# Expert steps in a fixed pattern of three scan pairs: two with gate and up products, one with down products

## The edit

A tile now takes exactly 12 pairs, from pair 16 + 12 i on: of every three pairs, two have a step's gate and up products each, and the third has none. The down products of a step are turns of kind "out" of their own: those of steps k and k + 1 (k even) stand together in the third pair, five pairs after step k. The next tile's rows turn stands in such a third pair, and the scan's own products (conv, delta, b, c, down) go to the next pair that has no step and no rows turn. The smaller works of ScalarE, GpSimd and SyncE for the next chunk (`WORK_AFTER`) are counted from the pairs of the conv and delta products. The eviction and the scatter of a tile's result follow its last "out" turn by one and two pairs. All 39 tiles, the four empty ones too, are in the pattern, so that the last ends some 28 pairs before the end.

```diff
@@ -25,7 +25,6 @@
 BATCHES = BLOCKS // BATCH
 EARLY = 8
 TR = 4
-LAG = 3
 H_RING, P_RING, B_RING, D_RING = 8, 8, 2, 4
 SETS = 4
 YH_RING = 6
@@ -37,64 +36,64 @@
 
 MOE_FIRST = 16
 PLACED_AT = 6
-MOE_LIVE, LIVE_TILES = 484, 35
-
-WORK_AT = dict(tanh=15, sigmoid=16, silu=17, right=18, exp=22, ln=23, less=24, sum=25, round=30, low=31, store=33, stack=37)
+TILE_PAIRS = 12
+
+WORK_AFTER = dict(tanh=("conv", 1), sigmoid=("conv", 2), silu=("conv", 3), right=("conv", 4), exp=("delta", 2), ln=("delta", 3),
+                  less=("delta", 4), sum=("delta", 5), round=("delta", 10), low=("delta", 11), store=("delta", 13),
+                  stack=("delta", 17))
 WORK_PARTS = dict(sum=4)
-PRODUCT_AT = {14: "conv", 20: "delta", 23: "b", 26: "c"}
-DOWN_AT = {6: 0, 8: 1}
 BIAS_AT = 61
 
 
-def expert_turns():
-
-    turns = [("rows", 0, 0)]
+def turns_by_pair():
+
+    by_pair = [[] for _ in range(PAIR_COUNT + 1)]
+    by_pair[MOE_FIRST - 1].append(("rows", 0, 0))
     for i in range(TILES):
+        first = MOE_FIRST + TILE_PAIRS * i
         for k in range(KS):
-            if k == TR and i + 1 < TILES:
-                turns.append(("rows", i + 1, 0))
-            turns.append(("step", i, k))
-    return turns
-
-
-def turns_by_pair():
-
-
-    experts, done, by_pair = expert_turns(), 0, []
-    live = LIVE_TILES * (KS + 1)
-    for s in range(PAIR_COUNT):
-        c, at, here = s // PAIRS, s % PAIRS, []
-        if at in PRODUCT_AT and c + 1 < NC:
-            here.append((PRODUCT_AT[at], c + 1, 0))
-        elif at in DOWN_AT and c > 0:
-            here.append(("down", c - 1, DOWN_AT[at]))
-        if s < MOE_LIVE:
-            due, most = (s - MOE_FIRST + 1) * live // (MOE_LIVE - MOE_FIRST), 1
-        else:
-            due, most = live + (s - MOE_LIVE + 1) * (len(experts) - live) // (PAIR_COUNT - MOE_LIVE), 2
-        while done < due and len(here) < most:
-            here.append(experts[done])
-            done += 1
-        by_pair.append(here)
-    by_pair.append(experts[done:] + [("down", NC - 1, 0), ("down", NC - 1, 1)])
+            by_pair[first + 3 * (k // 2) + k % 2].append(("step", i, k))
+            by_pair[first + 3 * (k // 2) + 5].append(("out", i, k))
+        if i + 1 < TILES:
+            by_pair[first + 8].append(("rows", i + 1, 0))
+
+    def next_free(s):
+
+        return next(p for p in range(s, PAIR_COUNT) if all(kind == "out" for kind, i, k in by_pair[p]))
+
+    for c in range(NC):
+        if c > 0:
+            at = PAIRS * c + 6
+            for h in range(2):
+                at = next_free(at)
+                by_pair[at].append(("down", c - 1, h))
+        if c + 1 < NC:
+            at = PAIRS * c + 14
+            for kind, apart in (("conv", 6), ("delta", 3), ("b", 3), ("c", 0)):
+                at = next_free(at)
+                by_pair[at].append((kind, c + 1, 0))
+                at += apart
+    by_pair[PAIR_COUNT] = [("down", NC - 1, 0), ("down", NC - 1, 1)]
     return by_pair
 
 
 BY_PAIR = turns_by_pair()
-
-
-TURNS = [t for here in BY_PAIR for t in here]
+PAIR_OF = {t: s for s, here in enumerate(BY_PAIR) for t in here}
+TURNS = [t for here in BY_PAIR for t in here if t[0] != "out"]
 NUMBER = {t: i for i, t in enumerate(TURNS)}
 
 
-def work_at(s):
-
-    c, at, here = s // PAIRS + 1, s % PAIRS, []
-    if c < NC:
-        for name, first in WORK_AT.items():
-            if 0 <= at - first < WORK_PARTS.get(name, 1):
-                here.append((name, c, at - first))
-    return here
+def work_by_pair():
+
+    work = [[] for _ in range(PAIR_COUNT)]
+    for c in range(1, NC):
+        for name, (kind, after) in WORK_AFTER.items():
+            for r in range(WORK_PARTS.get(name, 1)):
+                work[PAIR_OF[(kind, c, 0)] + after + r].append((name, c, r))
+    return work
+
+
+WORK = work_by_pair()
 
 
 def mamba_and_experts(nc, x, gam, bet, w_up, b_up, conv_w, conv_b, w_dl, b_dl, w_b2, w_c2, a_log,
@@ -325,7 +324,7 @@
             load_stack(0)
             for s in range(PAIR_COUNT):
                 c, at = s // PAIRS, s % PAIRS
-                for name, cc, r in work_at(s):
+                for name, cc, r in WORK[s]:
                     if name == "store":
                         store_parts(cc)
                     elif name == "stack":
@@ -344,9 +343,6 @@
                     sp.wait_ge(s_red, QUADS * (NC - 1) + 1)
                     for c in range(NC):
                         sp.dma_start(x_again[c], x[0, cols(c), :].rearrange("(n p) c -> p n c", p=P)).then_inc(s_again, 16)
-            for turn, i, k in BY_PAIR[PAIR_COUNT]:
-                if turn == "step" and k == 0:
-                    load_weights(i)
 
             sp.wait_ge(s_gated, NC)
             sp.wait_ge(s_carry, NC * QUADS)
@@ -430,6 +426,12 @@
                     pool.indirect_dma_start(results, bass.IndirectOffsetOnAxis(dest[:, SH * i + s:SH * i + s + 1], 0),
                                             o_sb[:, s, :], None).then_inc(s_res, 16)
 
+            def after_outs(here):
+
+                for turn, i, k in here:
+                    if turn == "out" and k == KS - 1:
+                        scatter_results(i)
+
             def after_turns(here):
 
                 for turn, i, k in here:
@@ -437,8 +439,6 @@
                         gather_rows(i + 1)
                     elif turn == "step":
                         hidden(i, k)
-                        if k == LAG and i:
-                            scatter_results(i - 1)
 
             def silu_of_left(c):
 
@@ -487,13 +487,15 @@
                 if s:
                     state_by_c(s - 1)
                     after_turns(BY_PAIR[s - 1])
+                if s > 1:
+                    after_outs(BY_PAIR[s - 2])
                 for b in batches_at(s):
                     values_of_halves(b)
                 if s == MOE_FIRST - 4:
                     pool.wait_ge(s_placed, 5)
                     pool.wait_ge(s_xst, 16 * 4)
                     gather_rows(0)
-                for name, c, r in work_at(s):
+                for name, c, r in WORK[s]:
                     if name == "silu":
                         silu_of_left(c)
                     elif name == "right":
@@ -505,9 +507,6 @@
                 if s % PAIRS == BIAS_AT:
                     bias_rows(s // PAIRS)
             state_by_c(PAIR_COUNT - 1)
-            after_turns(BY_PAIR[PAIR_COUNT - 1])
-            after_turns(BY_PAIR[PAIR_COUNT])
-            scatter_results(TILES - 1)
 
             for c in range(NC):
                 k = c % SETS
@@ -669,8 +668,12 @@
                         evict_c(i)
                     elif turn == "step":
                         tanh_and_up(i, k)
-                        if k == LAG - 1 and i:
-                            evict_out(i - 1)
+
+            def outs(here):
+
+                for turn, i, k in here:
+                    if turn == "out" and k == KS - 1:
+                        evict_out(i)
 
             scale_rows(0)
             scale_rows(1)
@@ -722,10 +725,10 @@
                         high_part(c)
                 if s % 4 == 1 and s >= 5:
                     save_carry((s - 5) // 4)
+                if s:
+                    outs(BY_PAIR[s - 1])
                 turns(BY_PAIR[s])
             save_carry(PAIR_COUNT // 4 - 1)
-            turns(BY_PAIR[PAIR_COUNT])
-            evict_out(TILES - 1)
 
             for c in range(NC):
                 act.wait_ge(s_f, c + 1)
@@ -975,12 +978,13 @@
                 c, at = s // PAIRS, s % PAIRS
                 if c and at == 5:
                     gate_chunk(c - 1)
-                if c and at - 2 in DOWN_AT:
-                    add_rows(c - 1, DOWN_AT[at - 2])
+                if s:
+                    for turn, t, h in BY_PAIR[s - 1]:
+                        if turn == "down":
+                            add_rows(t, h)
             scan(PAIR_COUNT - 1)
             gates(BY_PAIR[PAIR_COUNT - 1])
             gate_chunk(NC - 1)
-            gates(BY_PAIR[PAIR_COUNT])
             for h in range(2):
                 add_rows(NC - 1, h)
             v.wait_ge(s_add, 2 * NC)
@@ -1207,8 +1211,9 @@
 
                 for turn in here:
                     kind, t, k = turn
-                    if kind == "step" and KS * t + k >= LAG:
-                        expert_out(KS * t + k - LAG)
+                    if kind == "out":
+                        expert_out(KS * t + k)
+                        continue
                     bank_free(NUMBER[turn])
                     if kind == "rows":
                         transpose_rows(t)
@@ -1234,8 +1239,6 @@
                 turns(BY_PAIR[s])
             reduce_quad(PAIR_COUNT // 4 - 1)
             turns(BY_PAIR[PAIR_COUNT])
-            for k in range(KS * TILES - LAG, KS * TILES):
-                expert_out(k)
 
 
 # ---- launch: one core; the host only lays the arrays out ----
```

## What the kernel has to compute

```python
x = layernorm(x)                                   # 4096 rows of 256, "xn"
# s: a Mamba block: layer norm, x @ W_up, depthwise conv of 3, silu, then the selective scan over
# 4096 positions for 128 channels x 64 states:
#    h = exp(delta * A) * h + (delta * u) * B_t ;  y = sum over states of h * C_t  (+ u * D)
#    s = xn + (y * silu(right)) @ W_down + b_down
# g: silu of a mixture of 8 experts, top 2 by router logits, softmax weights:
#    eo = (silu(xn @ w1[e]) * (xn @ w3[e])) @ w2[e] ,  hidden size 1024
out = x_in + s * g
```

## The kernel as it stood

| | before |
|---|---|
| time, median of 3 | 1514.64 us |
| the profiled execution: time, span | 1516.97 us, 1515.0 us |
| TensorE busy | 1263.9 us (83%) |
| VectorE busy | 1199.2 us (79%) |
| GpSimd busy | 1121.9 us (74%) |
| ScalarE busy | 749.4 us (49%) |
| tenths of TensorE busy, 40 slices | 5847789989898999999999999987989799897720 |
| granted TensorE clock, 40 slices | 7578999999999999999999999999999999996555 |

### One profiled run, no edit

How to read it: one execution, slowest core, us unless ns; L and a number is a source line. 1 busy time by engine, 2 the same in 40 slices (tenths; PEclk the granted TensorE clock), 3 DMA queues, 4 the chain that set the end, 5 groups by cost and what they waited for, 6 DMA issues and landing times. The chain is left out here.

```text
span 1515.0 us, 21600 instructions
## 1 busy us (share of the span) xinstructions
PE 1263.9 (83%) x5800; PEld 915.9 (60%) x5800; DVE 1199.2 (79%) x1618; ACT 749.4 (49%) x1613; POOL 1121.9 (74%) x1090
## 2 busy tenths in 40 slices
PE   5847789989898999999999999987989799897720
PEld 5635357767676666666766667665767566675410
DVE  6746678978798788978887898777887688797738
ACT  1443564547454745456454655464546355355511
POOL 0265387879888787879887878787877778789853
PEclk7578999999999999999999999999999999996555
DMA  7012435446544564565374456335633554563336
GB/s 218 30 35 59 146 136 166 127 118 205 151 138 119 167 180 133 148 178 154 123 201 122 140 167 204 111 106 180 172 121 109 182 162 136 162 190 116 99 125 218
DMA packets 124963, 218.02 MB, mean 144 GB/s; under 512 B 15264, under 2 KB 40992, under 8 KB 124832
## 3 DMA queue, kind: packets, MB, share of 16 engines
q10 hardware_dynamic: 73728, 134.25, 30.8%
q1 hardware_dynamic: 43616, 61.82, 12.7%
q0 software_dynamic: 7488, 20.46, 4.3%
HBM read 191.57 MB, written 24.90 MB: 143 GB/s over the span
## 5 line engine op out<-in xcount | busy, mean ns | idle before, releaser
L409 POOL TENSOR_TENSOR arena<-arena,c_rep 128x512 f32<-128x512 f32 x512 | 602.7, 1183 | 193.3 <-DVE arena L937 186.8
L937 DVE TENSOR_TENSOR_SCAN arena<-bank,carry,arena 128x512 f32<-128x512 f32 x512 | 652.2, 1274 | 31.1 <-ACT bank L708 30.7
L1171 PE MATMUL bank<-xgT,wring 128*128 128x256 f32 x2240 | 537.4, 383 | 19.7 <-DMA wring<-in_w_all 6.8
L1171 PEld LDWEIGHTS bank<-xgT,wring 128*128 128x128 f32 x2240 | 430.1, 192 | 83.0 <-issue 17.6
L708 ACT ACTIVATE bank<-arena,a_neg 128x512 f32<-128x512 f32 x512 | 354.9, 693 | 94.2 <-ACT bank L708 47.7
L928 DVE TENSOR_TENSOR arena<-bank,b_rep 128x512 f32<-128x512 f32 x512 | 351.4, 686 | 38.5 <-PE bank L1184 18.2
L636 ACT ACTIVATE th<-bank 128x256 f32<-128x256 f32 x312 | 119.7, 384 | 457.1 <-PE bank L1171 432.2
L1140 PE MATMUL bank<-wring,hid 128*128 128x256 f32 x1120 | 300.5, 391 | 32.3 <-ACT o_sb L647 27.8
L1184 PE MATMUL bank<-stack,pick 128*128 128x512 f32 x512 | 278.1, 566 | 19.4 <-DVE arena L928 19.4
L1140 PEld LDWEIGHTS bank<-wring,hid 128*128 128x128 f32 x1120 | 206.1, 191 | 136.8 <-issue 90.0
L949 DVE SCALAR_TENSOR_TENSOR gt<-th,bank 128x256 f32<-128x256 f32 x312 | 127.6, 409 | 178.3 <-ACT th L636 111.9
(11 more groups left out here) (167 smaller groups left out, 850.4 us busy)
## 6 DMA issues: line engine op xcount, KB each, us to landing
arena<-delta_d ACTq DMA_DIRECT2D x512, 256.0 KB, 3.7
wring<-in_w_all SPq DMA_DIRECT2D x64, 384.0 KB, 4.2
arena<-results SPq DMA_DIRECT2D x16, 512.0 KB, 6.0
xn<-in_x SPq DMA_DIRECT2D x4, 1024.0 KB, 9.6
xn_d<-xn SPq DMA_DIRECT2D x4, 1024.0 KB, 5.9
parts_d<-spare SPq DMA_DIRECT2D x16, 256.0 KB, 3.8
stack<-parts_d SPq DMA_DIRECT2D x16, 256.0 KB, 5.4
out<-arena SPq DMA_DIRECT2D x8, 512.0 KB, 3.2
```

The lines of the kernel that those rows point to most:

```text
L409: pool.tensor_tensor(p_ring[:, s % P_RING, :], h_ring[:, s % H_RING, :], of_chunk(c_rep, c, 2), ALU.mult).then_inc(s_hc, 1)
L937: v.tensor_tensor_scan(out=h_ring[:, s % H_RING, :], data0=a_bank[s % 2][:, :], data1=b_ring[:, s % B_RING, :], initial=carry[:, q:q + 1], ...
L1171: ins = pe.matmul(bank[:, m * SLOT:(m + 1) * SLOT], wring[:, kk, (2 * m + h) * P:(2 * m + h + 1) * P], xgT[:, i % 2, h, :], start=(h == 0) ...
```

## Forecast, written ahead of the run

TensorE was taken to bound the full-tile stage; 1063 us of live pairs, 115 of empty-tile pairs and 57 of plain ones made 1235 against 1255, and with a shorter tail about 26 us saved: 1489 us, range 1455 to 1518.

## Timing with the edit

New time over old: 0.9532, so faster.

| | before | after |
|---|---|---|
| time, median of 4 runs each | 1514.57 us | 1444.22 us (1441.38 to 1447.18) |
| ratio, 95% interval | | 0.9532 [0.9501, 0.9563] |
| profiled span | 1515.0 us | 1445.4 us |

What follows compares the result with a forecast made beforehand.

Steps and rivals of the forecast that it cites:

- The shorter stage of full tiles: Full-tile stage: live tiles take 420 pairs, not 468, at 2.53 us a pair: 1063 us against 1179 before.
- TensorE's floor of "about 2.5" us a pair: Full-tile pairs: TensorE work rises from about 2.3 to 2.5 us, with 0.78 of spread and reduction.
- the 2.53 us a pair: Full-tile stage: estimated time of each of 420 pairs, 1063 us in all; before, 2.52 us a pair.
- the pairs after the full tiles: After the live tiles: 48 empty-tile pairs at about 2.4 us, 115; 28 plain pairs at VectorE's 2.03, 57.
- The tail: Program end: no wait for the last empty tile's scatter, which let results load 6 us after the last addition.
- The pairs become even: Full-tile stage: before, two pairs in three carry step and down product, 2.83 us, the third is VectorE-bound; now even.
- The wait for the eviction: Down products waiting for the finished tile's eviction, 19.4 us of the window: should go, as five pairs lie between.
- The danger forecast: Live stage: reduction in a step pair delays its gate, 2.65 us a pair, 50 us more, 1539 us; slower 0.12.

## Review

### Why the prediction was wrong in size

The forecast was 26 us faster, 1489 us, range 1455 to 1518; 1444.22 us was measured. The direction was right, but the forecast gain was less than half of the measured one.

- **The main cause: TensorE stopped waiting.** In the stage of full tiles it stood idle for 104 of 1175 us before and for 19 of 1035 after. Three sources are known.
  - The down products of a new tile waited for ScalarE to evict the finished tile. Moving that eviction ahead of one tanh, alone, took the kernel before from 1515.8 to 1488.6 us; putting it two pairs later in the changed kernel, with the scatter, cost 108 us (1552.3).
  - The two down products of a chunk hold a bank that other products need until VectorE has added them to xn. Before, that addition came two pairs later, and TensorE waited 15.6 us in 900 for it; in the changed kernel it comes in the next pair, and the wait is gone. No run changed this alone, so its price is argued: the old dealing at the new rate, with an early eviction and a lag of four steps, lost 16.1 us in 320 pairs against the new pattern with the same rate, eviction and lag, and 15.7 of them in the eight pairs around these products. A changed kernel with the products back at their old places, but the addition still in the next pair, had none of these waits (1431.7 us) and took 2.58 us a pair there, where the old dealing took 2.89.
  - The old order left the last three down products, the eviction and the scatter to the very end, behind the last chunk's own products. That is worth 11 us: 72.7 us from the last scan to the end with the old dealing at the new rate, 61.8 with the new pattern.
- **The shorter stage of full tiles, by itself, is a loss.** 12 pairs a tile by the old dealing (turns given to pairs in proportion, not in a fixed pattern) took 1531.2 us, 16 more than before. In a chain: 1515.2 before, 1531.2 with the rate, 1506.6 with the early eviction, 1493.0 with a lag of four steps, 1451.2 with the new pattern (regular places, sooner additions, shorter tail), 1444.2 with the down products of two steps together. The last edit is worth 7 us.
- **The step that failed: TensorE's floor of "about 2.5" us a pair, and with it the 2.53 us a pair.** Measured were 2.46 us over 420 pairs, of which TensorE was busy for 2.42 and idle for 0.04. So the idle time that the estimate left, 0.03, was nearly right, and the work was put too high. The sum took 0.78 us for a spread and a quarter of a reduction; its own parts, 0.43 and a quarter of 1.0, make 0.68, and the floor 2.42. The stage shrank by 140 us, not by 116: 24 us of the error.
- **Step of the sum: the pairs after the full tiles.** Empty-tile pairs were put at 2.4 us and plain ones at 2.03, with 2.12 and 1.96 measured: 79 us added and not 96, 17 us of the error. VectorE's durations added up, 0.69 and 1.27 and two thirds of a gate's 0.41, make 2.23, so part of the 2.4 has no row behind it. And even 2.23 is too much, since the instructions overlap: the scan starts 0.60 us after the multiply, which lasts 0.68, and a gate that need not wait adds 0.12 to 0.13 us to a pair, not its 0.40. VectorE of the changed kernel, one pair with a gate (2.11 us from scan to scan) and one without (1.98):

```profile
1237.02 1.27 DVE L940 TENSOR_TENSOR_SCAN arena<-bank,carry,arena 128x512 f32<-128x512 f32 x1
1238.21 0.40 DVE L952 SCALAR_TENSOR_TENSOR gt<-th,bank 128x256 f32<-128x256 f32 x1
1238.53 0.68 DVE L931 TENSOR_TENSOR arena<-bank,b_rep 128x512 f32<-128x512 f32 x1
1239.13 1.27 DVE L940 TENSOR_TENSOR_SCAN arena<-bank,carry,arena 128x512 f32<-128x512 f32 x1
1240.50 0.69 DVE L931 TENSOR_TENSOR arena<-bank,b_rep 128x512 f32<-128x512 f32 x1
1241.11 1.27 DVE L940 TENSOR_TENSOR_SCAN arena<-bank,carry,arena 128x512 f32<-128x512 f32 x1
```

- **The tail** was put at 6 us gained; it gave 13.2. The stretch up to pair 16 took 4.6 us more, but it varied from 187.9 to 194.2 us among the kernels tried, so that is not put down to the change. The errors of 24, 17, 7 and -5 us make up the 43 us between 26 and 69.6.
- **"The pairs become even"** was the reason given for a well fed TensorE, and it was the wrong one. With uneven pairs (step and down products together in two of three) the kernel took 1451.2 us, once the eviction was early enough. Bunching, though, does cost: the same kernel with four step pairs and then two light ones took 1488.9 us, and TensorE waited 30.3 us in 900 for VectorE's multiply, where it was 0.3.
- **The wait for the eviction** was named rightly, but the reason that it should go was not the right distance. The five pairs that it counts are the way from a step to its down products. A tile's last down products and the next tile's first are three pairs apart, with the eviction one pair behind the former. Its place within these three decides: one pair behind the last down products, it causes no wait in the changed kernel; three pairs behind, 58 us of waiting in 900. The additions to xn were not in the forecast at all.
- **The danger forecast**, gates delayed by denser pairs at 2.65 us a pair, did not come in the changed kernel (2.46). The old dealing at the new rate took 2.64 us a pair between pairs 64 and 384, but not for that reason alone: with an early eviction and a lag of four it was 2.56.

What stays open: of the 42 us between the old dealing with a lag of four (1493.0) and the new pattern (1451.2), 11 are the tail and about 16 stand at the additions between pairs 64 and 384; how much the regular places are worth by themselves was not measured. The run with four step pairs and two light ones bunches both kinds, and does not tell which of the two costs. In the old dealing with a lag of four, which has two light pairs in a row 30 times, TensorE waited only 2.0 us in 900 for the multiply. The part of the change that keeps the scan's own products out of the step pairs is a loss (1431.7 us without it, 12.6 less). It probably comes from two waits of 15.4 us together, where SyncE has stores for the next chunk ahead of its signal for a new tile's weights; this was not tried alone.

### What to carry to other kernels

Look for every wait of the bound engine that recurs once a tile or once a chunk, and ask what stands ahead of its releaser in the other engine's order. Here a wait of 1 us, 19 times in 900 us, cost 27 us in 1516, and moving one eviction ahead of one activation removed it. The Trainium skill, "Trainium Kernel Development and Optimization", section Best Practices, says that consistent bubbles can be a sign that SBUF or PSUM has run out; this trace agrees in that the program has all eight banks in use and a single one holds every tile's results, but the cure was an earlier eviction and not a further bank. A bank that is shared is best emptied in the next iteration and not in the one after: the waits for it, 15.6 us in 900, are gone. Where one engine may run only one or two iterations ahead of another, four heavy iterations and then two light ones were 38 us slower than two and one with the same work. And raising the rate of the added work gained nothing before its order was right (+16 us here).

### What was not expected of the hardware

- A wait on the busiest engine cost more than its length. With the eviction and the scatter of each tile two pairs later than in the changed kernel, TensorE waited 58 us in 900 for it, 73 us over the 1142 us of the stage of full tiles, and that stage was 107 us longer. The granted clock there was 0.96 instead of 0.99, and VectorE waited 83 us in 900 for spreads behind the waiting product, where it was 20.
- The granted clock was 1.00 from 1200 to 1229 us in the changed kernel and 0.56 from 1229 to 1330, after the full tiles had ended and TensorE's busy share had fallen from 99% to 81%: most of that stretch went at the lower of the two levels, 1.2 GHz, and a spread took 0.74 us on average instead of 0.59. It cost little, as VectorE was busy for 98.5 of those 101 us. The Trainium skill, "TensorE: Matmul & The Clock Gate", Part 1, says that the array has just the two states, 1.2 and 2.4 GHz, set by how busy it has been; the trace agrees.

```profile
1200.00:1229.00 29.00, 28.79 (x144) 22.24 (x143) 26.18 (x35) 16.01 (x38) 25.02 (x28) 1.00 0.51 151
1229.00:1330.00 101.00, 81.33 (x288) 47.23 (x288) 98.54 (x131) 58.77 (x134) 93.58 (x94) 0.56 0.60 182
```
